# A transformer block's feed forward: a ring of four PSUM banks, and maxima by one reduction over four channel groups

## The diff under test

The three `f_h` banks and the eighth bank become a ring of four. Every use of a bank (`h` a chunk of the first matmul, `t` a transposed input, `m` the transposed maxima, `r` the spread row) takes the next turn, and waits for the semaphore of the use four turns before. Silu writes `HS` in token pairs: eight neighbouring values are two tokens of four channel chunks. VectorE takes the maximum of the absolute values over four chunks in one reduction of `HS`, into one of four slots of `AM`; four slots are reduced to one half of `AMH`, and the two halves to `AMF`. Abs and `AB` go. GpSimd and ScalarE's last pass read in the new order; `HQ` is laid as before.

```diff
+NHB = 4
+XTR_AT, MAXT_AT, ROW_AT = (14, 28), 6, 9
+def bank_turns():
+    at, turns = {}, [("t", 2)]
+    for p in range(POS):
+        uses = [("h", p)] if p < NS else []
+        j = prelude_at(p)
+        if j is not None and p % HC in XTR_AT:
+            uses.append(("t", j))
+        i = p // HC - 1
+        if 0 <= i < NTC and p % HC == MAXT_AT:
+            uses.append(("m", i))
+        if 0 <= i < NTC and p % HC == ROW_AT:
+            uses.append(("r", i))
+        for u in uses:
+            at[u] = len(turns)
+            turns.append(u)
+    return at, turns
+def turn_bank(at, u):
+    return (at[u] + NHB - 1) % NHB
 def ffn_pe(t, g, S):
+    def bank_free(u):
+        k = at[u] - NHB
+        if k < 0:
+            return
+        what, n = turns[k]
+        t.wait_ge(S[{"h": "conv", "t": "xcol", "m": "hdiag", "r": "hrow"}[what]], n + 1)
...
-        if n >= 3:
-            t.wait_ge(S["conv"], n - 2)
+        bank_free(("h", n))
...
-            mm = t.matmul(g["f_h%d" % (n % 3)][:, 0:XW],
+            mm = t.matmul(g["f_h%d" % turn_bank(at, ("h", n))][:, 0:XW],
...
-            t.wait_ge(S["xcol"], min(TT, 2 * i + 5))
+            bank_free(("m", i))
             t.wait_ge(S["hmax"], i + 1)
...
 def ffn_act(s, g, S):
...
-            s.activation(HS[:, (n % RING) * TCH:(n % RING + 1) * TCH],
-                         g["U"][:, (n % URING) * TCH:(n % URING + 1) * TCH],
+            s.activation(free_ap(HS, (n % RING // 4) * 4 * TCH + 2 * (n % 4), [[8, TCH // 2], [1, 2]]),
+                         free_ap(g["U"], (n % URING) * TCH, [[2, TCH // 2], [1, 2]]),
                          AF.Silu).then_inc(S["silu"], 1)
-            if n % 4 == 3:
-                G = n // 4
-                s.wait_ge(S["silu"], n + 1)
-                if G:
-                    s.wait_ge(S["hamx"], G)
-                s.activation(g["AB"][:], HS[:, ((n - 3) % RING) * TCH:((n - 3) % RING + 4) * TCH],
-                             AF.Abs).then_inc(S["habs"], 1)
...
-            s.activation(g["HQ"][:, q0:q0 + 1024], HS[:, h0:h0 + 1024], AF.Identity,
+            s.activation(free_ap(g["HQ"], q0, [[TCH, 4], [2, TCH // 2], [1, 2]]),
+                         free_ap(HS, h0, [[2, 4], [8, TCH // 2], [1, 2]]), AF.Identity,
                          bias=g["MAG"][:, 1:2]).then_inc(S["hq"], 1)
...
 def ffn_pool(p_, g, S, SA=None):
...
-            p_.tensor_tensor(free_ap(HS, h0, [[TCH, 4], [1, TCH]]),
-                             free_ap(HS, h0, [[TCH, 4], [1, TCH]]),
-                             free_ap(g["SB"], (i % 2) * TCH, [[0, 4], [1, TCH]]),
+            p_.tensor_tensor(free_ap(HS, h0, [[8, TCH // 2], [2, 4], [1, 2]]),
+                             free_ap(HS, h0, [[8, TCH // 2], [2, 4], [1, 2]]),
+                             free_ap(g["SB"], (i % 2) * TCH, [[2, TCH // 2], [0, 4], [1, 2]]),
                              OP.mult).then_inc(S["hm"], 1)
...
 def ffn_dve(v, g, S):
...
-            v.wait_ge(S["habs"], G + 1)
-            if G % 8 == 0:
-                v.tensor_copy(AM[:], g["AB"][:]).then_inc(S["hamx"], 1)
-            else:
-                v.tensor_max(AM[:], AM[:], g["AB"][:]).then_inc(S["hamx"], 1)
-            v.drain()
+            v.wait_ge(S["silu"], 4 * G + 4)
+            v.tensor_reduce(free_ap(AM, 2 * (G % 4), [[8, TCH // 2], [1, 2]]),
+                            free_ap(HS, (4 * G % RING) * TCH, [[8, TCH // 2], [1, 2], [2, 4]]),
+                            AX.X, OP.max, apply_absolute_value=True).then_inc(S["hamx"], 1)
+            if G % 4 == 3:
+                v.drain()
+                half = G % 8 // 4
+                v.tensor_reduce(free_ap(g["AMH"], half * TCH, [[2, TCH // 2], [1, 2]]),
+                                free_ap(AM, 0, [[8, TCH // 2], [1, 2], [2, 4]]), AX.X, OP.max)
+                v.drain()
             if G % 8 == 7:
-                v.tensor_max(AM[:, 0:512], AM[:, 0:512], AM[:, 512:1024])
-                v.drain()
-                v.tensor_max(g["AMF"][:], AM[:, 0:256], AM[:, 256:512])
+                v.tensor_max(g["AMF"][:], g["AMH"][:, 0:TCH], g["AMH"][:, TCH:2 * TCH])
                 v.drain().then_inc(S["hmax"], 1)
```

More of the change, by code:

```diff
@@ L56, in ffn_xin, with ffn_xtr @@
                 bass.AP(g["dr"][src].tensor, j * 128 * D, [[D, 128], [1, D]])).then_inc(S["ldx%d" % (j % 2)], 16)
-def ffn_xtr(t, g, S, j):
+def ffn_xtr(t, g, S, j, bank=3):
     t.wait_ge(S["xq"], j + 1)
-    if j:
+    if 0 < j < 3:
         t.wait_ge(S["xcol"], j)
     for c in range(DC):
-        i = t.transpose(g["f_t"][:, c * 128:(c + 1) * 128],
+        i = t.transpose(g["f_t%d" % bank][:, c * 128:(c + 1) * 128],
                         g["XQ"][:, (j % 2) * D + c * 128:(j % 2) * D + (c + 1) * 128],
@@ L77, in ffn_xln, with ffn_xev @@
                  bias=g["RS"][:, 2 + j % 2:3 + j % 2]).then_inc(S["xn"], 1)
-def ffn_xev(s, g, S, j):
-    XQT = g["XQT"]
+def ffn_xev(s, g, S, j, bank=3):
+    XQT, xt = g["XQT"], g["f_t%d" % bank]
     i = j // 2
@@ L86, in ffn_xev @@
     s.activation(free_ap(XQT, (i % 3) * DC * XW + 1 + (j % 2) * 128, [[XW, DC], [1, 128]]),
-                 free_ap(g["f_t"], 0, [[128, DC], [1, 128]]), AF.Copy)
+                 free_ap(xt, 0, [[128, DC], [1, 128]]), AF.Copy)
     if j % 2 == 0 and j:
         s.activation(free_ap(XQT, ((i - 1) % 3) * DC * XW + XW - 1, [[XW, DC], [1, 1]]),
-                     free_ap(g["f_t"], 0, [[128, DC], [1, 1]]), AF.Copy)
+                     free_ap(xt, 0, [[128, DC], [1, 1]]), AF.Copy)
     if j % 2 == 1 and j < TT - 1:
@@ L95, in ffn_xev @@
         s.activation(free_ap(XQT, ((i + 1) % 3) * DC * XW, [[XW, DC], [1, 1]]),
-                     free_ap(g["f_t"], 127, [[128, DC], [1, 1]]), AF.Copy)
+                     free_ap(xt, 127, [[128, DC], [1, 1]]), AF.Copy)
     s.drain().then_inc(S["xcol"], 1)
@@ L1245, in ffn_pe @@
     W1T, W2T, XQT, HQ = g["W1T"], g["W2T"], g["XQT"], g["HQ"]
+    at, turns = bank_turns()
+    def bank_free(u):
[4 more added lines that the diff above has]
+        t.wait_ge(S[{"h": "conv", "t": "xcol", "m": "hdiag", "r": "hrow"}[what]], n + 1)
     def first(n):
@@ L1293, in ffn_pe @@
         j = prelude_at(p)
[L1294 to L1298, removed]
+        if j is not None and p % HC in XTR_AT:
+            bank_free(("t", j))
+            ffn_xtr(t, g, S, j, turn_bank(at, ("t", j)))
         i = p // HC - 1
-        if 0 <= i < NTC and p % HC == 6:
-            t.wait_ge(S["xcol"], min(TT, 2 * i + 5))
+        if 0 <= i < NTC and p % HC == MAXT_AT:
+            bank_free(("m", i))
             t.wait_ge(S["hmax"], i + 1)
             for k in range(NI):
-                mm = t.transpose(g["f_s"][:, k * 128:(k + 1) * 128],
+                mm = t.transpose(g["f_h%d" % turn_bank(at, ("m", i))][:, k * 128:(k + 1) * 128],
                                  g["AMF"][:, k * 128:(k + 1) * 128], g["CIDF"][:])
             mm.then_inc(S["hmaxt"], 1)
-        if 0 <= i < NTC and p % HC == 9:
+        if 0 <= i < NTC and p % HC == ROW_AT:
+            bank_free(("r", i))
             t.wait_ge(S["hdiag"], i + 1)
-            mm = t.matmul(g["f_s"][:, 256:512], g["ONES"][:], g["DG"][:],
+            mm = t.matmul(g["f_h%d" % turn_bank(at, ("r", i))][:, 0:256], g["ONES"][:], g["DG"][:],
                           start=True, stop=True)
@@ L1319, in ffn_act @@
     CW, CB = g["CONVP"], g["CONVB"]
+    at, _ = bank_turns()
     for p in range(POS + 1):
@@ L1324, in ffn_act @@
             s.activation(g["T0"][:, (p % 3) * TCH:(p % 3 + 1) * TCH],
-                         g["f_h%d" % (p % 3)][:, 0:TCH], AF.Identity,
+                         g["f_h%d" % turn_bank(at, ("h", p))][:, 0:TCH], AF.Identity,
                          scale=CW[:, (p % HC) * 3:(p % HC) * 3 + 1],
@@ L1362, in ffn_act @@
         if j is not None and p % HC in (15, 29):
-            ffn_xev(s, g, S, j)
+            ffn_xev(s, g, S, j, turn_bank(at, ("t", j)))
         i = p // HC - 1
-        if 0 <= i < NTC and p % HC == 10:
+        if 0 <= i < NTC and p % HC == ROW_AT + 1:
             s.wait_ge(S["hbc"], i + 1)
@@ L1368, in ffn_act @@
                 s.wait_ge(S["hm"], 8 * (i - 1))
-            s.activation(g["SB"][:, (i % 2) * TCH:(i % 2 + 1) * TCH], g["f_s"][:, 256:512],
+            s.activation(g["SB"][:, (i % 2) * TCH:(i % 2 + 1) * TCH],
+                         g["f_h%d" % turn_bank(at, ("r", i))][:, 0:256],
                          AF.Copy).then_inc(S["hrow"], 1)
@@ L1387, in ffn_pool @@
             p_.wait_ge(S["hrow"], i + 1)
-            p_.wait_ge(S["habs"], G + 1)
+            p_.wait_ge(S["hamx"], G + 1)
             h0 = (4 * G % RING) * TCH
-            p_.tensor_tensor(free_ap(HS, h0, [[TCH, 4], [1, TCH]]),
-                             free_ap(HS, h0, [[TCH, 4], [1, TCH]]),
-                             free_ap(g["SB"], (i % 2) * TCH, [[0, 4], [1, TCH]]),
+            p_.tensor_tensor(free_ap(HS, h0, [[8, TCH // 2], [2, 4], [1, 2]]),
+                             free_ap(HS, h0, [[8, TCH // 2], [2, 4], [1, 2]]),
```

(31 more changed lines are left out.)

## The computation

```python
def ffn(x, w1, conv_w, conv_b, w2):          # x: (8, 2048, 1024), hidden 4096
    h = bit_linear(x, w1)                    # act_quant(x) @ weight_quant(w1).T
    h = depthwise_conv1d(h, conv_w, conv_b)  # 3 taps along the tokens, padding 1
    h = silu(h)
    return bit_linear(h, w2)

def act_quant(x):                            # per token
    scale = 127.0 / clip(max(abs(x), axis=-1), 1e-05)
    return clip(round(x * scale), -128, 127) / scale

x = x + attn_a(layernorm(x));  x = x + ffn(layernorm(x))
x = x + attn_b(layernorm(x));  x = x + ffn(layernorm(x))   # the same weights again
```

## Where the time went without the edit

| | |
|---|---|
| time, median of 3 runs | 2641.38 us (2637.84 to 2644.64) |
| profiled execution, span | 2637.9 us (slowest of 8 cores: 2620.6 to 2637.9) |
| busy in the span | PE 2234.6, PEld 1276.1, DVE 1611.1, ACT 1870.8, POOL 625.0 us |
| busy in 2060 to 2560 us (500 us, second feed forward) | PE 428.66, PEld 272.88, DVE 391.01, ACT 388.69, POOL 148.73 us; granted clock 0.93 |

### One profiled run, no edit

One profiled execution on the slowest core, in us unless ns is written; L12 is line 12 of the kernel. 1 busy time (PEld: TensorE's weight loads), 2 busy tenths in 40 slices (PEclk: granted clock), 3 DMA queues, 4 the chain that ended last, 5 costly groups with the idle time before them and its releaser, 6 DMA issues.

```text
span 2637.9 us, 55015 instructions; the slowest of 8 cores (2620.6 to 2637.9 us)
## 1 busy us (share of the span) xinstructions
PE 2234.6 (85%) x17540; PEld 1276.1 (48%) x17540; DVE 1611.1 (61%) x3387; ACT 1870.8 (71%) x2471; POOL 625.0 (24%) x552
## 2 busy tenths in 40 slices
PE   4878888785688888997889999999986688888997
PEld 1434434343455555563445555555543455555563
DVE  2467787634877788772524545444444778877772
ACT  2567788742678777884459999999941677777885
POOL 2222222100033233334232222221100023333332
PEclk9989988897899999998899999999998889999999
DMA  7476676555001111003511000000327101111000
GB/s 211 160 216 201 200 223 210 183 175 210 33 9 49 49 49 41 33 33 111 161 49 34 18 18 18 18 2 2 97 85 258 41 9 49 49 49 41 33 33 32
DMA packets 103866, 230.26 MB, mean 87 GB/s; under 512 B 8226, under 2 KB 57508, under 8 KB 102564
## 3 DMA queue, kind: packets, MB, share of 16 engines
q1 hardware_dynamic: 103588, 226.75, 26.3%
HBM read 184.78 MB, written 41.94 MB: 86 GB/s over the span
## 4 chain that ended last, share of the span: by engine, by line
PE 50%; DVEq 14%; DVE 12%; ACT 9%; issue 8%; DMA 5%; POOL 2%; SPq 1%; ACTq 0%; POOLq 0%
PE f_y L1274 10%; PE f_h L1258 8%; PE s L668 7%; ACT PR L822 5%; PE o0b L690 4%; DVEq L1439 4%; PE m0b L628 4%; PE s L616 4%; PE s L757 3%; PE o1b L690 3%; DVEq L1429 3%; DVE T L1427 2%; PE m0a L628 2%; PE o2b L690 2%; ACT T L1324 2%
## 5 line engine op out<-in xcount | busy, mean ns | idle before, releaser
L822 ACT ACTIVATE PR<-s,LC 128x1024 bf16<-128x1024 f32 (+1 forms) x832 | 841.1, 1070 | 157.4 <-PE s L668 121.7
L1258 PE MATMUL f_h<-XQT,W1T 128*128 128x258 bf16 x4096 | 579.7, 290 | 148.3 <-DVE U L1430 135.1
L1258 PEld LDWEIGHTS f_h<-XQT,W1T 128*128 128x128 fp8e4 x4096 | 415.5, 103 | 329.9 <-issue 191.2
L1274 PE MATMUL f_y<-W2T,HQ 128*128 128x512 fp8e4 x2048 | 536.1, 391 | 22.8 <-ACT HQ L1357 15.5
L1390 POOL TENSOR_TENSOR HS<-HS,SB 128x1024 f32<-128x1024 f32 x128 | 325.3, 2570 | 320.4 <-ACT SB L1369 320.1
L1324 ACT ACTIVATE T<-f_h,CONVB,CONVP 128x256 f32<-128x256 f32 x512 | 285.6, 558 | 135.8 <-PE f_h L1258 131.1
L668 PE MATMUL s<-QT,KT 64*128 64x512 bf16 (+3 forms) x1664 | 325.9, 386 | 47.1 <-ACT PR L822 43.8
L1427 DVE SCALAR_TENSOR_TENSOR T<-f_h,CONVP,T 128x256 f32<-128x256 f32 x512 | 245.9, 480 | 190.1 <-ACT T L1324 164.4
L1274 PEld LDWEIGHTS f_y<-W2T,HQ 128*128 128x128 bf16 x2048 | 200.4, 100 | 211.4 <-issue 59.2
L1430 DVE SCALAR_TENSOR_TENSOR U<-f_h,CONVP,T 128x256 f32<-128x256 f32 x512 | 247.8, 484 | 40.8 <-issue 3.0
L1333 ACT ACTIVATE HS<-U 128x256 f32<-128x256 f32 x512 | 208.5, 408 | 46.0 <-DVE U L1430 45.9
(11 more groups left out here) (162 smaller groups left out, 2689.2 us busy)
## 6 DMA issues: line engine op xcount, KB each, us to landing
WU<-w SPq DMA_DIRECT2D x64, 512.0 KB, 5.2
AXIN<-w SPq DMA_DIRECT2D x44, 512.0 KB, 4.9
AXIN<-x SPq DMA_DIRECT2D x24, 512.0 KB, 6.4
WST<-wqkv SPq DMA_DIRECT2D x24, 512.0 KB, 7.8
AXIN<-xb SPq DMA_DIRECT2D x24, 512.0 KB, 4.9
W1T<-w1q SPq DMA_DIRECT2D x8, 1024.0 KB, 13.3
XIN<-xa SPq DMA_DIRECT2D x16, 512.0 KB, 5.7
W2T<-w2q SPq DMA_DIRECT2D x8, 1024.0 KB, 10.7
```

The costliest lines, as they stand in the source:

```text
L822: s.activation(free_ap(PR, (n % PRING) * 1024 + r * 128, w), free_ap(SC[n % 2], r * 128, w), AF.Exp, scale=0.125, bias=LC[:, 28 + c % 2:29 ...
L1258: mm = t.matmul(g["f_h%d" % (n % 3)][:, 0:XW], W1T[:, d * DH + ch * 128:d * DH + (ch + 1) * 128], XQT[:, x0 + d * XW:x0 + (d + 1) * XW], s ...
L1274: mm = t.matmul(g["f_y%d" % (2 * k + half)][:], HQ[:, (m % QRING) * TCH + k * 128:(m % QRING) * TCH + (k + 1) * 128], W2T[:, ch * D + half ...
```

## On the chip

Run time went down by 2.7%.

The kernel after takes 2572.65 us (median), the kernel before 2640.07 us beside it, 67 us between the medians; the ratio is 0.9734, 95% interval 0.9715 to 0.9752, some 70 us less. The profiled execution has a span of 2565.5 us.

What follows compares the result with a forecast made beforehand. The prediction took a chain between three engines, none full, to bound the feed-forward stages. Removing 6 us of TensorE's wait in each of 16 tiles makes 96 us: 2641 - 96 = 2545 us, range 2485 to 2615.

Steps and rivals of the forecast that it cites:

- A chain between three engines sets the pace, and TensorE waits for the convolution's last step: Feed-forward stages: no engine is full; of a 72.1 us tile TensorE waits about 6.5 us for VectorE's second convolution step.
- One read stream would not be held up, and the work would shrink little: VectorE: seven maxima, 13.8 us a tile, become ten reductions, 12.1 us; the 3.3 us spikes beside GpSimd's multiply go.
- Abs, 8.4 us of ScalarE a tile, was listed as a second cause: ScalarE is late because of Abs, before which it also idled 3.8 us a tile; the change removes its 8.4 us.
- The fourth bank lets TensorE run ahead over what is left: PSUM ring: a fourth bank lets TensorE run one more chunk ahead over the remaining VectorE spikes; no separate size given.
- the transposes and row matmuls in the ring cost something back: PSUM ring: transposes and row matmuls now take turns with the chunks, costing back a little; no number given.
- Nearly all of TensorE's wait goes, 6 us a tile: Feed-forward stages: nearly all of TensorE's wait, about 6.5 us a tile, was expected to go, gaining 6 us a tile.
- Strided pairs could halve the rate and make VectorE the bound at about 76 us a tile: Strongest way to slower: strides halve reductions (24 us a tile) or GpSimd's multiply, giving 2705 us; chance of slower 0.12.
- Sixteen tiles in two stages gain it: All 16 tiles of the two feed-forward stages gain 6 us each, 96 us; tails and attention stages stay.

## Review

### Why the direction was right and the size too large

**The main cause.** Most of the gain of 70 us comes from the maximum on VectorE: as an operation on two tiles in SBUF it was held up by GpSimd's multiply, also on SBUF (up to 3.31 us beside it, 1.22 us otherwise), and as a reduction of one tile it is not (1.21 us, never over 1.22). Four runs show it. With the reductions and the token pairs alone, three banks kept, the kernel took 2574.5 us where the kernel before took 2638.7. With Abs alone left out (the maxima then of signed values) it took 2624.7 us. When GpSimd's multiply was cut to a sixteenth of its tokens in that last kernel, the same two-operand maxima took 1.22 us at the median and never over 1.39, and the kernel 2537.9 us, while the same cut in the kernel with reductions brought it from 2574.5 to 2566.8 us only. Less work is not the cause: where no long multiply is met, the kernel with the two-operand maxima is the faster one. The Trainium skill, "SBUF — State Buffer", section "Who interferes with whom", says that a VectorE instruction with two SBUF inputs contends with a GpSimd instruction that reads SBUF, and that one with at most one SBUF input, outside VectorE's two-port modes, does not; this trace agrees on both, with 3.31 us against 1.21 us.

Point by point:

- *A chain between three engines sets the pace, and TensorE waits for the convolution's last step.* Right: leaving work out on ScalarE (Abs, 14 us) or giving TensorE one more bank (13 us) each moved little, taking VectorE's stretched maxima away moved much.
- *One read stream would not be held up, and the work would shrink little.* The first is right: ten reductions at 1.21 us make 12.1 us a tile, the forecast's own number, and the stretching is gone. The work itself grew: seven maxima of 1.22 us, a copy and two small maxima made 10.3 us a tile where nothing held them up, the ten reductions and a small maximum make 12.5 us.
- *Abs, 8.4 us of ScalarE a tile, was listed as a second cause.* It is a small one: leaving it out of the kernel before was worth 14 us, and putting it back into the kernel after cost 25 us. Whether it pays more once the maxima are out of the way stays open, as the intervals of the two overlap.
- *The fourth bank lets TensorE run ahead over what is left.* It does, and it is worth nearly nothing: alone 13 us (ratio 0.9951), and on top of the reductions 0.9734 against 0.9748, within the intervals. TensorE runs ahead into other waits: for the convolution it waited less (27.1 us in 300 before, 17.4 with the ring alone), for ScalarE's quantized chunks (1.5 to 8.7 us) and for the scale of the row (0.9 to 4.3 us) more. That the transposes and row matmuls in the ring cost something back, no run shows.
- *Nearly all of TensorE's wait goes, 6 us a tile.* Right in part. The tile got 5.4 us shorter (72.1 to 66.7 us), close to the forecast. But in 300 us the wait for the convolution fell only from 27.1 to 7.9 us, and one of 8.1 us came at the row matmul (7.7 us with the reductions and the three old banks, so it is not the ring's). In all, TensorE's wait fell by 4.4 us a tile, from 9.7 to 5.3 us; the rest is mostly its busy time, which fell from 62.3 to 61.6 us a tile as its clock rose (below).
- *Strided pairs could halve the rate and make VectorE the bound at about 76 us a tile.* They did not: a reduction took 1.21 us. Nor do the rows give 76 us: VectorE was busy for 391 of 500 us, 56.4 us a tile, and 24 us of reductions in place of some 15 us of maxima would make it 65 us, less than the 72.1 us of a tile.
- *Sixteen tiles in two stages gain it.* **This step failed.** 16 x 6 us made 96 us and the kernel gained 70, because only the first five tiles or so of a stage's eight run at the pace that was read off. The ends of the tiles in the second feed forward show it, on core 0 of the kernel before and then of the kernel after (start in us, length, the four instructions that end a tile):

```profile
2399.59 2.72 DVE L1416 SCALAR_TENSOR_TENSOR XRES<-f_y,FSC,XRES 128x512 f32<-128x512 f32 x4
2471.87 2.72 DVE L1416 SCALAR_TENSOR_TENSOR XRES<-f_y,FSC,XRES 128x512 f32<-128x512 f32 x4
2532.45 2.71 DVE L1416 SCALAR_TENSOR_TENSOR XRES<-f_y,FSC,XRES 128x512 f32<-128x512 f32 x4
2580.43 2.73 DVE L1416 SCALAR_TENSOR_TENSOR XRES<-f_y,FSC,XRES 128x512 f32<-128x512 f32 x4 [4.02 <-PE f_y L1274]
2612.92 2.73 DVE L1416 SCALAR_TENSOR_TENSOR XRES<-f_y,FSC,XRES 128x512 f32<-128x512 f32 x4 [29.76 <-PE f_y L1274]
```

```profile
2337.16 2.72 DVE L1443 SCALAR_TENSOR_TENSOR XRES<-f_y,FSC,XRES 128x512 f32<-128x512 f32 x4
2403.86 2.72 DVE L1443 SCALAR_TENSOR_TENSOR XRES<-f_y,FSC,XRES 128x512 f32<-128x512 f32 x4
2464.97 2.71 DVE L1443 SCALAR_TENSOR_TENSOR XRES<-f_y,FSC,XRES 128x512 f32<-128x512 f32 x4
2514.04 2.73 DVE L1443 SCALAR_TENSOR_TENSOR XRES<-f_y,FSC,XRES 128x512 f32<-128x512 f32 x4 [4.01 <-PE f_y L1308]
2546.09 2.73 DVE L1443 SCALAR_TENSOR_TENSOR XRES<-f_y,FSC,XRES 128x512 f32<-128x512 f32 x4 [29.32 <-PE f_y L1308]
```

The first interval shrinks from 72.3 to 66.7 us. The three others do not: 60.6, 48.0 and 32.5 us before, 61.1, 49.1 and 32.1 us after. In the first of them TensorE is the bound: in the kernel before it was busy nearly throughout and waited 0.3 us, although two of the seven maxima there took 1.76 and 2.26 us:

```profile
2475.00:2530.00 55.00, 54.94 (x372) 35.83 (x371) 41.31 (x77) 47.98 (x82) 14.95 (x7) 1.00 0.11 39
```

VectorE has no inputs left to normalize and quantize by then; that this is what lets it keep up is argued and not tested. (The columns: the stretch, its length, then busy us and instructions of PE, PEld, DVE, ACT and POOL, the granted clock, and the share and rate of DMA.) On core 0 the second feed forward got 31 us shorter: 10.4 us up to its first tile's end (169.8 to 159.4 us from the first matmul by `w1`), 22.0 us in the four intervals after it (288.4 to 266.4 us), and 1.2 us longer in the last three. The first feed forward, read in the same way, got 7.7 us, 24.0 us and, in the last three, 1.9 us shorter, 34 in all. Together that is 65 of the 67 us by which core 0's span fell. At the 5.5 and 6.0 us that a tile gained in the four intervals, a stage gained as much as 5.7 and 5.6 tiles, not eight. The forecast multiplied a nearly right price by too many tiles.

TensorE's granted clock rose too, in 2100 to 2500 us on core 1 from 0.94 to 0.98 of its upper level, 2.4 GHz. Why, the runs do not show. Less waiting in sum is not it: in 2150 to 2450 us the clock was 0.98 as well with the ring of four banks alone and with Abs alone left out, and there TensorE waited for 41.3 and 39.6 us, against 40.4 us before. What the clock is worth can be read from the ring alone: with as much waiting as before a tile took 71.2 instead of 72.1 us, as the matmuls by `w1` took 276 instead of 284 ns. So the 13 us of that kernel seem to have come with the clock, and by this estimate about as much is contained in the 70 us.

Still open: why the kernel with two-operand maxima and the cut multiply (2537.9 us) is 29 us faster than the one with reductions and the same cut (2566.8 us). The reductions are more work (12.5 against 10.3 us a tile), and silu and the last pass write or read the pairs a little slower (407 to 427 ns and 1148 to 1229 ns each); the runs do not separate these.

### What to carry to other kernels

When one instruction's mean hides several lengths, look at what another engine runs beside the long ones: here the cure was an operation with one SBUF input, not less work. Multiply a gain per tile only by the tiles that run at the pace it was read from; the last tiles of a pipeline can have another bound, as the last three of eight had here. A deeper buffer pays little when it only moves the producer to its next wait.

### What the runs showed of the hardware

- GpSimd's multiply suffers as well: 2.34 us at the shortest and 3.36 us at the longest in the kernel before, 2.00 to 2.03 us in the kernel after. One that began at 2217.72 us, during a maximum of VectorE, took 3.34 us. Even its shortest time fell with the pair layout, at 1024 elements in both; why is not shown.
- A reduction over four values 8 bytes apart, in pairs, took 1.21 us for 1024 elements, as long as a reduction of 1024 adjacent ones (1.21 us). Half the rate, which was feared of such strides, did not appear.
- VectorE's convolution steps, which have one input in PSUM and one in SBUF, took 480 and 484 ns on average before and 479 and 484 ns after, and none over 486 ns; three of them ran inside the multiply of 3.34 us named above.
